# Attention layer in three-step rounds: three score banks, two job banks, one transpose bank

## The edit

A round has three steps, and a batch six rounds. Scores go to three banks, in which the steps' two key heads are laid out so that each step's pair of products goes to two banks; the outputs `ps_y` take two banks in place of one; jobs rotate through two banks in place of three; and the probabilities' transposes, two banks for a round before, share one: each step's transposes are copied out before the next step's are made. Each of the three transposes of a round follows one early job. `probs` has two buffers of three steps in place of three of two. The jobs are dealt anew to the rounds, and V 0 and V 1 of the next batch move into its own first round. TensorE makes 36 transposes of the identity behind its first one, and 10 in the PRE part behind its round 3, all into a bank that nobody reads then.

```diff
-ROUNDS = STEPS // 2
-JOB_BANKS = 3
+GROUP = 3
+ROUNDS = STEPS // GROUP
+JOB_BANKS = 2
...
-            pt = sb("pt", [P, 2, 512], scope=attn)
+            pt = sb("pt", [P, GROUP, 512], scope=attn)
...
-            probs = sb("probs", [P, 3, 2, REP, P], scope=attn)
+            probs = sb("probs", [P, 2, GROUP, REP, P], scope=attn)
...
-            ps_score = [psum.enter_context(nc.psum_tensor(f"ps_score{i}", [P, 512], F32)) for i in range(2)]
+            ps_score = [psum.enter_context(nc.psum_tensor(f"ps_score{i}", [P, 512], F32)) for i in range(3)]
...
-            ps_pt = psum.enter_context(nc.psum_tensor("ps_pt", [P, 2, 512], F32))
-            ps_y = psum.enter_context(nc.psum_tensor("ps_y", [P, 512], F32))
+            ps_pt = psum.enter_context(nc.psum_tensor("ps_pt", [P, 512], F32))
+            ps_y = psum.enter_context(nc.psum_tensor("ps_y", [P, 2, 512], F32))
...
+        JOBS_AT = {0: [("Q", 4, 0), ("O", 4, -1), ("V", 0, 0), ("V", 1, 0)],
+                   1: [("Q", 5, 0), ("O", 5, -1), ("K", 1, 0), ("V", 2, 0)],
+                   2: [("Q", 6, 0), ("O", 6, -1), ("Q", 7, 0), ("V", 3, 0), ("T", 0, 3), ("T", 1, 3)],
+                   3: [("X", 0, 1), ("O", 7, -1), ("O", 0, 0), ("X", 1, 1), ("S", 0, 5), ("T", 2, 3), ("T", 3, 3), ("T", 4, 3),
+                       ("T", 5, 3)],
+                   4: [("Q", 0, 1), ("O", 1, 0), ("K", 0, 1), ("Q", 1, 1), ("S", 1, 5), ("T", 6, 3), ("T", 7, 3), ("B", 0, 3),
+                       ("B", 1, 3)],
+                   5: [("Q", 2, 1), ("O", 2, 0), ("O", 3, 0), ("Q", 3, 1), ("F", 0, 3), ("F", 1, 3), ("B", 2, 3), ("B", 3, 3)]}
...
         def early_jobs(phase, d):
-            return jobs_of(phase, d)[:1]
+            return jobs_of(phase, d)[:GROUP]
...
+        def score_place(un, g):
+            bank = ((0, 1), (0, 2), (1, 2))[un.slot][g]
+            return ps_score[bank], 256 * ((0, 0), (1, 0), (1, 1))[un.slot][g]
...
# ScalarE
+            def pt_part(b, u):
+                un = Unit(u)
+                act.wait_ge(pt_mm, at(b, STEPS, 4 + u + 1))
+                if u % GROUP == 0:
+                    act.wait_ge(y_mm, at(b, ROUNDS, 2 + u // GROUP))
+                act.activation(pt[0:un.keys, un.slot, 0:2 * un.cols], ps_pt[0:un.keys, 0:2 * un.cols], ACT.Copy)\
+                    .then_inc(pt_done, 1)
...
+                    if now:
+                        exps(b, units[0])
+                        exps(b, units[1])
                     if has(phase, 0 if d >= 2 else -1):
                         y_hi_part(b, d - 2)
...
+                    if lag:
+                        pt_part(b, before[0])
+                    take_out(phase, b, early[0:1])
+                    if now:
+                        exps(b, units[2])
+                    if lag:
+                        pt_part(b, before[1])
+                    take_out(phase, b, early[1:2])
+                    if lag:
+                        pt_part(b, before[2])
+                    take_out(phase, b, early[2:3])
...
# VectorE, mask_and_max
+                dve.wait_ge(score_mm, at(b, 2 * STEPS, 2 * GROUP * (u // GROUP + 1)))
...
# TensorE
+            def keep_busy(n):
+                for _ in range(n):
+                    pe.transpose(ps_pt[:, 0:P], ident[:, :], ident[:, :])
+
+            keep_busy(36)
...
+            def transpose_probs(b, u):
+                un = Unit(u)
+                pe.wait_ge(norm_done, at(b, STEPS, 3 + u + 1))
+                pe.wait_ge(pt_done, at(b, STEPS, 1 + u))
...
             def body(phase, b):
                 for d in range(ROUNDS):
                     if has(phase, 0):
-                        scores_of(phase, b, 2 * d)
-                        scores_of(phase, b, 2 * d + 1)
+                        for u in units_of(d):
+                            scores_of(phase, b, u)
                     if has(phase, 0 if d >= 2 else -1):
                         outputs_of(phase, b, d - 2)
-                    for job in early_jobs(phase, d):
+                    jobs = jobs_of(phase, d)
+                    for i, u in enumerate(units_of(d - 1)):
+                        for job in jobs[i:i + 1]:
+                            job_product(phase, b, job)
+                        if has(phase, 0 if d >= 1 else -1):
+                            transpose_probs(b, u)
+                    for job in jobs[GROUP:]:
                         job_product(phase, b, job)
-                    if has(phase, 0 if d >= 1 else -1):
-                        transpose_probs(b, d - 1)
-                    for job in jobs_of(phase, d)[1:]:
-                        job_product(phase, b, job)
+                    if phase == PRE and d == 3:
+                        keep_busy(10)
```

More of the change, by code:

```diff
@@ L183, in layer_kernel @@
             ps_o = psum_ffn.enter_context(nc.psum_tensor("ps_o", [P, 512], F32))
-            ps_th0 = psum_ffn.enter_context(nc.psum_tensor("ps_th0", [P, 512], F32))
             ps_tx = psum_ffn.enter_context(nc.psum_tensor("ps_tx", [P, 512], F32))
-            ps_th = [ps_th0, psum_ffn.enter_context(nc.psum_tensor("ps_th1", [P, 512], F32))]
+            ps_th = [psum_ffn.enter_context(nc.psum_tensor(f"ps_th{i}", [P, 512], F32)) for i in range(2)]
         x_loaded = sem("x_loaded")
@@ L423, in query_rows, with units_of, output_places, by_rows @@
             return qq[un.pair][HD * g:HD * g + HD, :, :, :].rearrange("p h j e -> p (h j e)")[:, first:first + un.rows]
[L425 to L430, removed]
+        def units_of(d):
+            return [GROUP * d + i for i in range(GROUP)]
+        def output_places(d):
+            a, b, c = (Unit(u) for u in units_of(d))
+            return [(slice(a.q0, b.q0 + b.n), 0, slice(0, a.cols + b.cols)), (slice(c.q0, c.q0 + c.n), 1, slice(0, c.cols))]
+        def score_place(un, g):
+            bank = ((0, 1), (0, 2), (1, 2))[un.slot][g]
+            return ps_score[bank], 256 * ((0, 0), (1, 0), (1, 1))[un.slot][g]
         def by_queries(y, toks):
             return y[:, :, toks].rearrange("p j (h e) -> p j h e", e=2)
-        def by_rows(cols):
-            return ps_y[:, cols].rearrange("p (h j e) -> p j h e", j=REP, e=2)
+        def by_rows(bank, cols):
+            return ps_y[:, bank, cols].rearrange("p (h j e) -> p j h e", j=REP, e=2)
         block = ctx.enter_context(nc.Block())
@@ L473, in body @@
                 for d in range(ROUNDS):
-                    if phase == FIRST and 1 <= d < 7:
-                        c = d + 1
+                    if phase == FIRST:
+                        c = d + 2
                         sp.wait_ge(x_loaded, 16 + 16 * c)
@@ L559, in normalise_probs @@
                 un = Unit(u)
-                p = probs[0:un.rows, u // 2 % 3, un.slot, 0:2 * un.groups, 0:un.keys]
-                pool.wait_ge(rec_ready, at(b, ROUNDS, 1 + u // 2 + 1))
+                p = probs[0:un.rows, u // GROUP % 2, un.slot, 0:2 * un.groups, 0:un.keys]
+                pool.wait_ge(rec_ready, at(b, ROUNDS, 1 + u // GROUP + 1))
                 pool.tensor_tensor(p, p, row_rec[0:un.rows, un.slot, 0:2 * un.groups].unsqueeze(2)
@@ L566, in body @@
                 for d in range(ROUNDS):
-                    if d in KEY_ROUNDS and has(phase, KEY_ROUNDS[d][2]):
-                        lay_out_keys(phase, b, *KEY_ROUNDS[d])
+                    for blocks, pair, when in KEY_ROUNDS.get(d, ()):
+                        if has(phase, when):
+                            lay_out_keys(phase, b, blocks, pair, when)
                     if has(phase, 0):
-                        normalise_probs(b, 2 * d)
-                        normalise_probs(b, 2 * d + 1)
-                    if has(phase, 1) and d == 1:
+                        for u in units_of(d):
+                            normalise_probs(b, u)
+                    if has(phase, 1) and d == 0:
                         power(b)
@@ L575, in body @@
                         scale_power(b)
-                    if phase == LAST and d in TERN_ROUNDS:
-                        clip_ternary(TERN_ROUNDS.index(d))
+                    if phase == LAST:
+                        for part in TERN_ROUNDS.get(d, ()):
+                            clip_ternary(part)
             def drain():
@@ L668, in exps, with take_out @@
                 last.then_inc(exp_done, 1)
[L670 to L682, removed]
+            def pt_part(b, u):
+                un = Unit(u)
+                act.wait_ge(pt_mm, at(b, STEPS, 4 + u + 1))
+                if u % GROUP == 0:
+                    act.wait_ge(y_mm, at(b, ROUNDS, 2 + u // GROUP))
+                act.activation(pt[0:un.keys, un.slot, 0:2 * un.cols], ps_pt[0:un.keys, 0:2 * un.cols], ACT.Copy)\
+                    .then_inc(pt_done, 1)
             def y_hi_part(b, d):
                 act.wait_ge(y_mm, at(b, ROUNDS, 2 + d + 1))
-                for toks, cols in output_columns(2 * d):
-                    last = act.activation(by_queries(y_hi, toks), by_rows(cols), ACT.Copy)
+                for toks, bank, cols in output_places(d):
```

(99 more changed lines are left out.)

99 lines of the change are left out of this document (48 added, 51 removed), and 8 rows, old and new, of the table JOBS_AT.

## The computation

```python
# X: (8, 512, 256), f32; all weights f32
Q = (layernorm(X) @ Wq).reshape(b, t, 16, 64);  K, V = ... .reshape(b, t, 4, 64)   # repeated 4 times
mask = (j <= i) & ((j < 4) | (j >= i - 63))
P = softmax(where(mask, Q @ K.T / 8, -inf));  x = X + (P @ V).reshape(b, t, 1024) @ Wo
h = gelu(ln(ln(x)) @ ternary(w1).T + b1)      # 256 -> 1024, layer norms with gain and bias
out = x + ln(h) @ ternary(w2).T + b2          # 1024 -> 256
```

## The kernel as it stood

| | |
|---|---|
| time, median of 3 | 650.84 us |
| profiled execution: its own time / its span | 651.99 us / 650.2 us |
| mean granted TensorE clock | 0.997 |
| TensorE (PE) busy | 617.0 us, 95% |
| ScalarE (ACT) busy | 503.7 us, 77% |
| VectorE (DVE) busy | 471.6 us, 73% |
| GpSimd (POOL) busy | 308.3 us, 47% |

### Profiler output for the unedited kernel

How to read it: one execution, slowest core, us unless ns; L and a number is a source line. 1 busy time by engine, 2 the same in 40 slices (tenths; PEclk the granted TensorE clock), 3 DMA queues, 4 the chain that set the end, 5 groups by cost and what they waited for, 6 DMA issues and landing times.

```text
span 650.2 us, 16866 instructions
## 1 busy us (share of the span) xinstructions
PE 617.0 (95%) x4860; PEld 518.9 (80%) x4860; DVE 471.6 (73%) x2313; ACT 503.7 (77%) x1621; POOL 308.3 (47%) x350
## 2 busy tenths in 40 slices
PE   3988999999999999999999999989998999999997
PEld 2766888788888878788887887878677999999886
DVE  6566777767767866875776687566667988888984
ACT  4497777868777687687778768768776999999894
POOL 1333334334353442524334343345345878878774
PEclk9989999999999999999999999999999999999999
DMA  7514001001000100100000010013000100000001
GB/s 202 199 38 156 26 19 35 1 5 36 13 5 20 30 0 5 44 6 5 28 22 0 9 45 0 6 30 96 2 2 0 34 24 32 24 24 32 25 24 42
DMA packets 23601, 21.87 MB, mean 34 GB/s; under 512 B 4928, under 2 KB 22800, under 8 KB 23568
## 3 DMA queue, kind: packets, MB, share of 16 engines
q1 hardware_dynamic: 22752, 19.90, 10.1%
q10 hardware_dynamic: 816, 1.57, 0.7%
HBM read 10.23 MB, written 4.19 MB: 22 GB/s over the span
## 4 chain that ended last, share of the span: by engine, by line
PE 53%; POOL 15%; ACT 14%; issue 10%; DVE 7%; POOLq 0%; DVEq 0%; ACTq 0%
PE ps_job L1131 11%; PE ps_job L1132 9%; PE ps_job L1133 9%; POOL q L589 9%; ACT probs L665 8%; PE ps_y L1180 8%; PE ps_score L1150 7%; PE ps_pt L1161 6%; POOL probs L591 4%; POOL scale L595 2%; PE ps_job L1200 1%; ACT pt L681 1%; ACT y_hi L687 1%; ACT w_raw L731 1%; PE ps_job L1240 1%
## 5 line engine op out<-in xcount | busy, mean ns | idle before, releaser
L665 ACT ACTIVATE probs<-probs,neg_max 120x128 f32<-120x128 f32 (+3 forms) x544 | 207.0, 384 | 109.4 <-DVE neg_max L883 109.3
L562 POOL TENSOR_TENSOR probs<-probs,row_rec 120x512 f32<-120x512 f32 (+1 forms) x144 | 135.2, 960 | 275.9 <-DVE row_rec L894 275.9
L665 ACT ACTIVATION_READ_ACCUMULATOR probs<-probs,neg_max 120x1 f32 (+2 forms) x544 | 103.0, 189 | 0.0
L883 DVE CUSTOM_DVE_ANT_0 probs<-ps_score,mask_block 120x128 f32<-120x128 f32 (+1 forms) x416 | 92.5, 281 | 8.9 <-issue 8.7
L589 POOL TENSOR_TENSOR q<-w_raw,gain 128x1024 f32<-128x1024 f32 x32 | 76.9, 2403 | 36.6 <-ACT w_raw L731 36.6
L1180 PE MATMUL ps_y<-pt,v_all 128*64 128x240 f32 (+3 forms) x576 | 72.1, 371 | 11.3 <-ACT pt L681 5.5
L1131 PE MATMUL ps_job<-wo_hi,y_hi 128*128 128x256 f32 x256 | 77.8, 304 | 0.3 <-DVE x_all L860 0.3
L1150 PE MATMUL ps_score<-kb,q 64*120 64x128 f32 (+3 forms) x1088 | 77.6, 281 | 0.3 <-DVE q L832 0.3
L1150 PEld LDWEIGHTS ps_score<-kb,q 64*120 64x120 f32 (+2 forms) x1088 | 64.3, 180 | 15.2 <-issue 9.7
L1132 PE MATMUL ps_job<-wo_lo,y_hi 128*128 128x256 f32 x256 | 71.6, 280 | 0.0
L1133 PE MATMUL ps_job<-wo_hi,y_lo 128*128 128x256 f32 x256 | 71.5, 279 | 0.0
(11 more groups left out here) (144 smaller groups left out, 1493.3 us busy)
## 6 DMA issues: line engine op xcount, KB each, us to landing
x_all<-in_L_attn_X_dram SPq DMA_DIRECT2D x8, 512.0 KB, 3.6
out_dram<-pt SPq DMA_DIRECT2D x32, 128.0 KB, 1.7
w_raw<-in_L_ffn_w_dram SPq DMA_DIRECT2D x2, 1024.0 KB, 7.4
v_all<-v_st SPq DMA_DIRECT2D x16, 112.0 KB
st_wq<-in_L_attn_Wq_dram ACTq DMA_DIRECT2D x1, 1024.0 KB, 6.7
st_wo<-in_L_attn_Wo_dram SPq DMA_DIRECT2D x4, 256.0 KB, 4.1
v_all<-v_st SPq DMA_DIRECT2D x16, 64.0 KB
v_all<-v_all SPq DMA_DIRECT2D x56, 4.0 KB
```

What stands on the lines that cost most here:

```text
L562: pool.tensor_tensor(p, p, row_rec[0:un.rows, un.slot, 0:2 * un.groups].unsqueeze(2) .to_broadcast([un.rows, 2 * un.groups, un.keys]), ALU ...
L665: last = act.activation(p, p, ACT.Exp, scale=-1.0, bias=neg_max[0:un.rows, un.slot, 2 * r + g:2 * r + g + 1], accum_out=row_sum[0:un.rows, ...
L883: last = dve.tensor_tensor_reduce(probs[0:un.rows, u // 2 % 3, un.slot, group, 0:un.keys], ps_score[g][0:un.rows, col:col + un.keys], mask ...
```

## A guess before measuring

The prediction took ScalarE's late copies out of the single transpose bank to bound the rounds, about 10.4 us each, 1.0 more than TensorE needs. Sum: 650.8 + 40 (rounds) - 3 (start) = 688 us, range 655 to 702.

## Timing with the edit

The kernel now needs 9.3% more time.

The changed kernel takes 712.25 us (median of 6 runs, 709.72 to 714.20) against 651.43 us of the kernel before in the same sessions: 1.093 times as long, 95% interval 1.0897 to 1.0962. The span of the profiled execution went from 650.2 to 707.9 us, its mean granted clock from 0.997 to 0.986.

What follows compares the result with a forecast made beforehand.

Steps and rivals of the forecast that it cites:

- TensorE sets the pace before, with 9.4 us for a three-step round: Ring of batches: TensorE busy 59.3 of 60 us; two-step rounds of 6.3 us become about 9.4 us if it still set them.
- Fewer switches and more transpose groups cancel: Per batch: three fewer switches between scores, outputs and jobs, nine more transpose groups, tenths of a microsecond each, cancel.
- A loop through the single transpose bank sets the round: Third step's transposes wait for ScalarE's copy behind all exponentials: 9.6 us, with late jobs about 10.4 us a round.
- The size, 40 us for all rounds: 1.0 us more than TensorE needs, six rounds in eight batches: 48 us, less where steps are short, some 40.
- The dummies and the start, at most some 3 us: First 5 us: 512-wide products last 0.63 instead of 0.40 us; dummies that warm the clock save at most some 3 us.
- The way to the other side: ScalarE catches up, TensorE never waits for a copied bank, only the start is gained: 648 us; faster by over 0.3%: 0.14.

## Review

### Why the prediction was right in direction and wrong in size

**What decided the time.** The kernel takes 712.3 us in place of 651.4 because TensorE is held back by two limits that lie one behind the other. First come the PSUM banks: with one transpose bank (before: two) and two job banks (before: three), TensorE waits until ScalarE, in its fixed order, has worked through the exponentials of two and then three steps: 65 waits ahead of the transposes, 41.9 us over the run. Given back alone, the second transpose bank brought the kernel to 703.9 us and the third job bank to 702.6 us; both together to 680.9 us. (In these kernels the third step of a round writes over the first step's outputs, and with both banks over its scores too, so work and instructions stay but the values do not: they price the banks and are no kernels to use.) Behind the banks, and nearly invisible in the changed kernel (1.7 us), lies the wait for V rows copied by DMA, with the half clock that TensorE has after it: without that wait but with the change's banks the kernel took 710.1 us, with all banks as well 654.1 us, level with the kernel before to 0.4%. So the banks account for the outcome: the loss is there with or without the wait for the copies, and once the banks are given back that wait is worth 27 us. The three-step rounds, the new deal of the jobs and the dummies all stayed in the kernel of 654.1 us, so none of them is the cause. That the banks are needed is not shown: they cost what they do with this order of ScalarE's queue, and a better order was not run without the wait for the copies.

**TensorE sets the pace before, with 9.4 us for a three-step round: right.** The kernel before takes 56.0 us a batch of the loop, 9.3 for three steps, and with two transpose and three job banks and no copies to wait for, a batch of three-step rounds took 55.9 us. In the loop a round of three is not slow as such.

**Fewer switches and more transpose groups cancel: right to a few tenths of a microsecond a batch.** The 55.9 and 56.0 us of the sentence before hold both.

**A loop through the single transpose bank sets the round: right in the wait and its length, too narrow in the bank.** The prediction had the third step's transposes wait for the copy of the second's, which ScalarE makes behind all exponentials of the round. It put the last transposes' end 9.6 us behind the round's start, with the first exponential at about 2.3 us. In a measured round the first exponential came at 2.5 us (253.25 against 250.79), and the job behind the last transposes started at 9.8 us (260.55). The second transposes too waited, 0.43 us, which the sum had no need of, as it followed ScalarE. At full clock four of the loop's six batches took 62.1 to 62.3 us, 10.4 a round: the 10.4 us of the prediction. But it named the transpose bank alone. With that bank given back and nothing else TensorE met the same lateness at the two job banks (25.9 us of waits), and 8 of 61 us came back. Neither the job banks nor the V copies had a place in its account. The length of this kernel's rounds could be told without them; what a bank given back is worth could not.

**The size, 40 us for all rounds: wrong, and this is the step that failed.** The prediction took a round 1.0 us longer, multiplied by six rounds and eight batches to 48 us, and put "less where steps are short: some 40". The 1.0 us was right, as above. The step from 48 to 40 had no row behind it, and nothing was spared: at full clock every batch of the loop lost 6.2 us (62.2 against 56.0), which is 50 us for eight. The sum also had no term for what else came, 11 us: two of the loop's batches had a few microseconds at half clock and lost 1.6 us more each; batch 0 lost 7.4 us, 1.2 more than 6.2; and the last batch with everything behind it lost 12.8 us, 6.6 more. In the last, some 4.4 us remained even with two transpose and three job banks and no wait for copies (238.0 against 233.5 us), so this part is not the banks'; what it is was not found. Together that is 60.6 us in place of 40, and less the 2.9 us of the start it is the 57.7 us by which the span grew. Either error alone would have left the time inside the range (650.8 + 50 - 3 = 698; 650.8 + 40 + 11 - 3 = 699); both together, 708.4, passed its end at 702, and the median of six runs, 712.25, lies somewhat above the profiled execution's 709.72. The mean granted clock, 0.986 against 0.997, is an estimated 8 us of the 57.7 (707.9 x 0.014 less 650.2 x 0.003); it lies in part in the first and the last batch.

**The dummies and the start, at most some 3 us: right in size, not run by itself.** The first scores came 2.9 us earlier. The 512-wide products of that stage, the first of which lasted 0.63 us before, now last 0.40 us from the second on, at full clock, behind 36 dummies between 3.24 and 10.2 us and 10 more behind the X transposes:

```profile
11.28 1.26 PE L1153 MATMUL ps_pt<-ident 128*128 128x128 f32 x10
13.11 0.47 PE L1160 MATMUL ps_job<-xt_hi,wk_hi 128*128 128x512 f32 x1 [0.57 <-DVE xt_lo L837]
```

Two V jobs, 1.4 us, have left that stage as well, and waits of 0.67 and 0.98 us have come, so the 2.9 us are not the dummies' alone.

**The way to the other side, that ScalarE catches up and only the start is gained (648 us): did not come.** It needs more than an earlier copy. Moving the second copy ahead of the third step's exponentials, and the first ahead of the second's, cut the waits for the transpose bank from 41.9 to 11.9 us, and the kernel still took 706.6 us: the wait for V copies rose from 1.7 to 19.7 us, that of the scores for Q from 6.1 to 10.9, and the mean granted clock fell from 0.986 to 0.973. The Trainium skill, Trainium Kernel Development and Optimization, Best Practices, says that consistent bubbles in a trace can mean that SBUF or PSUM has run out. That agrees: of the 65 waits for ScalarE's copy at the transposes, in every batch, 4 were left (2.8 us) with both banks given back.

**Why the V copies became a limit.** Before, V 0 was made in the batch ahead, its copies were issued at 134.7 us, those of V 1 10.7 us after the batch's first scores at 136.8, and the outputs that need both started 19.9 us after them:

```profile
134.69 2.15 SPq L468 DMA_DIRECT2D v_all<-v_all  x3
...
147.49 4.99 SPq L468 DMA_DIRECT2D v_all<-v_st  x7
...
156.65 1.03 PE L1180 MATMUL ps_y<-pt,v_all 128*64 128x240 f32 x8
```

Now both sets start behind V 1, 10.4 us after the first scores (157.87 against 147.51), queue up one after the other, and the first outputs of a three-step round already hold step 3, which needs them:

```profile
157.87 2.19 SPq L473 DMA_DIRECT2D v_all<-v_all  x3
160.11 1.29 SPq L475 DMA_DIRECT2D v_all<-v_all  x2
161.45 4.93 SPq L473 DMA_DIRECT2D v_all<-v_st  x7
166.42 1.28 SPq L475 DMA_DIRECT2D v_all<-v_all  x2
```

The last are issued until 167.7 us, 20.2 us into the batch; the outputs start at 168.9 us. In the changed kernel the banks delay TensorE just enough for that, and once they don't, it waits 2.4 to 2.7 us in each batch of the loop, 5.2 in the first and 3.7 in the last.

**What stays open.** Making V 0 and V 1 a batch earlier with the change's own banks gave 703.6 us, 9 us less by the medians, without a difference of that size between the profiled executions; an estimated 6 us of it are a higher granted clock (0.990 against 0.982 on average), whose cause is open. What the last batch and the part behind it lose beyond the banks is open too. A kernel with the change's banks that starts the copies earlier and has ScalarE's better order was not run.

### What to carry to other kernels

When steps are grouped more coarsely, list for each PSUM bank the instruction that frees it and what stands ahead of that instruction in its engine's fixed queue: an engine with a quarter of its time free can still hold back TensorE in every round. Waits that lie one behind the other must be taken away together to be priced; here two banks were worth 8 and 10 us singly and 31 together, and the wait behind them was worth 2 us or 27. And multiply a loss per round by all rounds unless a row shows which of them are spared, and give the first and last stages and the clock terms of their own: here they held 11 of 61 us.

### What the runs showed of the hardware

In the run with two transpose and three job banks TensorE waited 2.7 us for V copies (103.3 to 106.0 us). Its granted clock was still 1.00 in that time, fell to 0.50 (its lower level, 1.2 GHz) about a microsecond after it was busy again, and was 1.00 once more from 111 us; a 512-wide product took 0.63 us there and 0.40 us at full clock. The same wait of 2.4 us at 283 to 285.5 us in that run was followed by no fall: the clock stayed 1.00.

The same holds for shorter waits. In the changed kernel each of the loop's six batches has two waits close together, one of 1.45 us at the transposes (1.44 to 1.47) and one of 0.5 us behind it. The clock fell behind them in two of the six batches (0.50 at 248 to 251 us and at 375 to 377 us), and these batches took 1.6 us longer; in the other four it did not. So in these traces the length of a wait alone does not tell whether it costs clock. On the whole the many short waits of the changed kernel cost less clock than the few longer ones: its mean was 0.986, which is an estimated 20 us at the lower level (707.9 x 0.014 / 0.5), against 44 us (683.8 x 0.032 / 0.5) in the run with both banks, which was nevertheless 31 us faster.

Small copies inside the chip's memory take their issuing queue's time: the 14 copies of one batch's V 0 and V 1 rows took 9.8 us from the first issue to the end of the last (157.87 to 167.70), 0.7 us each.
